# Masked cross attention: one PSUM bank for the scores, two for the values' outputs, and the work of a batch change in other steps

**Trace summary.** How to read it: one execution, slowest core, us unless ns; L and a number is a source line. 1 busy time by engine, 2 the same in 40 slices (tenths; PEclk the granted TensorE clock), 3 DMA queues, 4 the chain that set the end, 5 groups by cost and what they waited for, 6 DMA issues and landing times. The chain is left out here.

```text
span 1323.6 us, 22637 instructions
## 1 busy us (share of the span) xinstructions
PE 1229.8 (93%) x7864; PEld 995.9 (75%) x7864; DVE 732.5 (55%) x2184; ACT 667.2 (50%) x1668; POOL 533.0 (40%) x505
## 2 busy tenths in 40 slices
PE   5799987999999999789999999889999988999998
PEld 4676654667776776678888888679998977788885
DVE  5477644757758666453333333756666655633337
ACT  3676653656566566334444443466555643333333
POOL 3311005545544454235555554133322322455546
PEclk9999997999999999889999999999999998999999
DMA  7011101000000000411111110000000002333422
GB/s 245 21 37 31 32 12 49 1 1 1 1 1 1 1 1 1 146 61 48 48 48 48 48 48 1 22 0 1 1 1 1 1 1 84 112 112 111 123 69 96
DMA packets 43328, 55.27 MB, mean 42 GB/s; under 512 B 6592, under 2 KB 36032, under 8 KB 42976
## 3 DMA queue, kind: packets, MB, share of 16 engines
q1 hardware_dynamic: 43232, 54.03, 13.5%
HBM read 48.64 MB, written 1.18 MB: 38 GB/s over the span
## 5 line engine op out<-in xcount | busy, mean ns | idle before, releaser
L106 PE MATMUL ps<-c_hT,c_w_parts 128*128 128x512 f32 x768 | 181.2, 392 | 0.6 <-DVEq L1439 0.6
L106 PEld LDWEIGHTS ps<-c_hT,c_w_parts 128*128 128x128 f32 x768 | 143.1, 189 | 29.1 <-issue 0.7
L106 PE MATMUL ps<-e_hT,e_up 128*128 128x512 f32 x576 | 139.8, 395 | 0.1
L1495 POOL TENSOR_TENSOR c_act<-c_hidden,c_act 128x512 fp32r<-128x512 f32 x64 | 81.6, 1296 | 131.4 <-ACT c_act L1395 131.4
L1862 POOL TENSOR_TENSOR d_prob<-d_prob,d_inv 128x512 f32<-128x512 f32 x64 | 66.6, 1042 | 157.8 <-DVE d_inv L1817 157.6
L106 PEld LDWEIGHTS ps<-e_hT,e_up 128*128 128x128 f32 x576 | 109.1, 190 | 24.8 <-DVE e_hidden L2105 0.5
L1229 POOL TENSOR_TENSOR b_prob<-b_prob,b_inv 128x256 f32<-128x256 f32 (+1 forms) x128 | 103.6, 830 | 43.7 <-DVE b_inv L1094 43.6
L1177 ACT ACTIVATE b_prob<-b_prob,b_nmax 128x128 f32<-128x128 f32 (+1 forms) x256 | 113.4, 447 | 8.2 <-DVE b_nmax L1105 8.0
L1735 ACT ACTIVATE d_prob<-d_prob,d_nmax 128x256 f32<-128x256 f32 x128 | 64.4, 504 | 86.4 <-DVE d_nmax L1812 86.4
L1392 ACT ACTIVATE c_sil<-ps 128x512 f32<-128x512 f32 x64 | 38.4, 599 | 135.4 <-PE ps L106 135.4
L1435 DVE TENSOR_TENSOR c_hidden<-c_sil,ps 128x512 f32<-128x512 f32 x64 | 44.0, 688 | 110.9 <-ACT c_sil L1392 110.7
(11 more groups left out here) (327 smaller groups left out, 2826.2 us busy)
## 6 DMA issues: line engine op xcount, KB each, us to landing
c_w<-in_L_ffn_w SPq DMA_DIRECT2D x48, 256.0 KB, 3.1
e_raw<-in_e_blocks SPq DMA_DIRECT2D x24, 384.0 KB, 3.2
e_spread<-e_weights SPq DMA_DIRECT2D x16, 384.0 KB, 4.4
a_kz<-a_kT SPq DMA_DIRECT2D x128, 32.0 KB, 1.8
e_spread<-e_weights SPq DMA_DIRECT2D x16, 256.0 KB, 4.3
wq<-in_L_ffn_wq SPq DMA_DIRECT2D x1, 2048.0 KB, 11.5
wo<-in_L_ffn_wo SPq DMA_DIRECT2D x1, 2048.0 KB, 16.8
wq<-in_L_xattn_Wq SPq DMA_DIRECT2D x1, 2048.0 KB, 11.0
```

Source lines behind the costliest of these rows:

```text
L106: mm = pe.matmul(out, lhsT[a], rhs[b], start=start and n == 0, stop=stop and n == len(terms) - 1)
L1495: pool.tensor_tensor(act_in[:, n % 2, 1, a, :], hidden[:, n % 2, a, :], act_in[:, n % 2, 0, a, :].bitcast(F32), ALU.subtract).then_inc(s_a ...
```

**Old kernel.**

- Time, median of 3 runs: 1326.86 us (1326.84 to 1327.23)
- Profiled execution: time, span: 1325.39 us, 1323.6 us
- TensorE busy over the span: 1229.8 us, 93%
- VectorE, ScalarE, GpSimd busy over the span: 732.5, 667.2, 533.0 us
- The stage's loop in the trace, first scores to last exponential: about 864 to 1078 us
- 920 to 935 us: TensorE, VectorE, ScalarE busy, granted clock: 15.00, 9.73, 9.01 us, 1.00
- 935 to 974 us: the same: 36.14, 24.60, 22.29 us, 0.96

**Reference program.**

```python
q = (text_hidden @ Wq).reshape(B, T_text, N_HEADS, HEAD_DIM).transpose(0, 2, 1, 3)
k = (vision_tokens @ Wk) ...   # repeated for GROUPS = 2 query heads each
v = (vision_tokens @ Wv) ...
scores = jnp.einsum('bhtd,bhsd->bhts', q, k) / scale
scores = jnp.where(mask, scores, -jnp.inf)
attn = jnp.nan_to_num(jax.nn.softmax(scores, axis=-1), nan=0.0)
out = jnp.einsum('bhts,bhsd->bhtd', attn, v)
return out.transpose(0, 2, 1, 3).reshape(B, T_text, N_HEADS * HEAD_DIM) @ Wo
```

**Change tried.** Scores get one PSUM bank instead of two, and the freed bank becomes a second one for the values' outputs, used in turn. The layer norm of a finished batch is split into statistics, combination and one result per tile, each in an even step of its own; the work on the next context moves to even steps too. The mask is widened and turned into its additive form by GpSimd; VectorE's reduction over it comes after the weights are folded. The rest of the diff splits the norm's helpers accordingly.

```diff
+def vector_statistics(dve, n, src):
     for i in range(n.tiles):
         dve.bn_stats(n.st[:, i, :], src(i)).then_inc(n.step, 1)
+def vector_combined(dve, n, turn):
     first = turn * n.steps + n.tiles
     dve.wait_ge(n.step, first)
...
+def layernorm_combined(dve, n, turn):
+    vector_combined(dve, n, turn)
     dve.scalar_tensor_tensor(out=n.ve[:, :], ...).then_inc(n.var, 1)
...
-D_SCORE_BANKS = (0, 1)
+D_SCORE_BANKS = (0,)
...
-    AT_VARIANCE, AT_RESULT = AT_ADD + 1, AT_ADD + 4
+    AT_STATISTICS, AT_COMBINED, AT_RESULT = AT_ADD + 2, AT_ADD + 6, (AT_ADD + 10, AT_ADD + 12)
...
-        TRANS, VALS, QS, Y = (2, 3), 4, (5, 6), 7
+        TRANS, VALS, QS, Y = (2, 3), (1, 4), (5, 6), 7
...
                     pe.wait_ge(s_probT_rest, TPB * j + TPB)
-                    pe.wait_ge(s_o_rest, j)
+                    if j >= 2:
+                        pe.wait_ge(s_o_rest, j - 1)
                     for k in range(TPB):
-                        mm = split_matmul(pe, ps[:, VALS, :], ...
+                        mm = split_matmul(pe, ps[:, VALS[j % 2], :], ...
...
-                    b, r = divmod(s + 5, PER_BATCH)        # ScalarE: context
+                    b, r = divmod(s + 6, PER_BATCH)
...
-                dve.wait_ge(s_mask, 16)
-                dve.tensor_copy(mask[:, :, :], mask8[:, :, :]).then_inc(s_away, 1)
-                dve.wait_ge(s_away, 1)
-                dve.tensor_scalar(away[:, :, :], mask[:, :, :], -1.0, -NEG, ALU.add, ALU.mult).then_inc(s_away, 1)
-                dve.tensor_reduce(some[:, :], mask[:, :, :], AX.X, ALU.max).then_inc(s_some, 1)
...
                 for n in range(D_KV, D_KV + FOLDS):
                     fold(n)
+                dve.wait_ge(s_away, 1)
+                dve.tensor_reduce(some[:, :], mask[:, :, :], AX.X, ALU.max).then_inc(s_some, 1)
                 dve.wait_ge(s_some, 1)
...
-                    b, r = divmod(s + 6, PER_BATCH)        # VectorE: context
+                    b, r = divmod(s + 8, PER_BATCH)
...
-                    b, r = divmod(s + 4, PER_BATCH)        # VectorE: context_rest
+                    b, r = divmod(s + 2, PER_BATCH)
...
-                    b = ended(s, AT_VARIANCE)
+                    b = ended(s, AT_STATISTICS)
                     if b is not None:
                         dve.wait_ge(s_x, b + 1)
-                        layernorm_variance(dve, m.e_ln, lambda i: m.x[:, b * TPB + i, :], b)
-                    b = ended(s, AT_RESULT)
+                        vector_statistics(dve, m.e_ln, lambda i: m.x[:, b * TPB + i, :])
+                    b = ended(s, AT_COMBINED)
                     if b is not None:
-                        layernorm_result(dve, m.e_ln, ...)
+                        layernorm_combined(dve, m.e_ln, b)
+                    for i in range(TPB):
+                        b = ended(s, AT_RESULT[i])
+                        if b is not None:
+                            n, at = m.e_ln, b * TPB + i
+                            dve.wait_ge(n.rstd, b + 1)
+                            dve.tensor_scalar(h[:, at, :], m.x[:, at, :], n.mean[:, i:i + 1], n.r[:, i:i + 1], ...)
...
             def _(pool):
                 gpsimd_rstd(pool, ln, m, 0)
+                pool.wait_ge(s_mask, 16)
+                pool.tensor_copy(mask[:, :, :], mask8[:, :, :]).then_inc(s_away, 1)
+                pool.wait_ge(s_away, 1)
+                pool.tensor_scalar(away[:, :, :], mask[:, :, :], -1.0, -NEG, ALU.add, ALU.mult).then_inc(s_away, 1)
...
-                    b = ended(u + 1, AT_VARIANCE)
+                    b = ended(u + 1, AT_COMBINED)
```

More of the change, by code:

```diff
@@ L227, in __init__ @@
         self.step, self.var, self.rstd, self.done = (t.sem(f"{name}_{s}") for s in ("step", "var", "rstd", "done"))
-def vector_moments(dve, n, src, turn):
+def vector_statistics(dve, n, src):
     for i in range(n.tiles):
         dve.bn_stats(n.st[:, i, :], src(i)).then_inc(n.step, 1)
+def vector_combined(dve, n, turn):
     first = turn * n.steps + n.tiles
@@ L244, in vector_moments @@
     dve.wait_ge(n.step, first + 6)
+def vector_moments(dve, n, src, turn):
+    vector_statistics(dve, n, src)
+    vector_combined(dve, n, turn)
 def layernorm_variance(dve, n, src, turn):
-    vector_moments(dve, n, src, turn)
+    vector_statistics(dve, n, src)
+    layernorm_combined(dve, n, turn)
+def layernorm_combined(dve, n, turn):
+    vector_combined(dve, n, turn)
     dve.scalar_tensor_tensor(out=n.ve[:, :], in0=n.diff2[:, :], scalar=0.25, in1=n.half[:, :],
@@ L1672, in values @@
                     pe.wait_ge(s_probT_rest, TPB * j + TPB)
-                    pe.wait_ge(s_o_rest, j)
+                    if j >= 2:
+                        pe.wait_ge(s_o_rest, j - 1)
                     for k in range(TPB):
-                        mm = split_matmul(pe, ps[:, VALS, :], [vals[:, b % 2, r, k, :] for r in range(2)],
+                        mm = split_matmul(pe, ps[:, VALS[j % 2], :], [vals[:, b % 2, r, k, :] for r in range(2)],
                                           [probT[:, j % 3, r, k, :, :].rearrange("p a n -> p (a n)") for r in range(2)],
@@ L1751, in _ @@
                         act.wait_ge(s_pv, j + 1)
-                        act.activation(of_pair(j)[0], ps[:, VALS, :], ACT.Copy).then_inc(s_o, 1)
-                    b, r = divmod(s + 5, PER_BATCH)
+                        act.activation(of_pair(j)[0], ps[:, VALS[j % 2], :], ACT.Copy).then_inc(s_o, 1)
+                    b, r = divmod(s + 6, PER_BATCH)
                     if r == 0 and 1 <= b < BATCH:
@@ L1833, in _ @@
                         hi, lo = of_pair(j)
-                        dve.tensor_tensor(lo, ps[:, VALS, :], hi.bitcast(F32), ALU.subtract).then_inc(s_o_rest, 1)
-                    b, r = divmod(s + 6, PER_BATCH)
+                        dve.tensor_tensor(lo, ps[:, VALS[j % 2], :], hi.bitcast(F32), ALU.subtract).then_inc(s_o_rest, 1)
+                    b, r = divmod(s + 8, PER_BATCH)
                     if r == 0 and 1 <= b < BATCH:
                         context(b)
-                    b, r = divmod(s + 4, PER_BATCH)
+                    b, r = divmod(s + 2, PER_BATCH)
                     if r == 0 and 1 <= b < BATCH:
@@ L1846, in _ @@
                         dve.tensor_tensor(mine, ps[:, Y, :].rearrange("p (t n) -> p t n", t=TPB), mine, ALU.add).then_inc(s_x, 1)
-                    b = ended(s, AT_VARIANCE)
+                    b = ended(s, AT_STATISTICS)
                     if b is not None:
                         dve.wait_ge(s_x, b + 1)
-                        layernorm_variance(dve, m.e_ln, lambda i: m.x[:, b * TPB + i, :], b)
-                    b = ended(s, AT_RESULT)
+                        vector_statistics(dve, m.e_ln, lambda i: m.x[:, b * TPB + i, :])
+                    b = ended(s, AT_COMBINED)
                     if b is not None:
-                        layernorm_result(dve, m.e_ln, lambda i: m.x[:, b * TPB + i, :], lambda i: h[:, b * TPB + i, :], b)
+                        layernorm_combined(dve, m.e_ln, b)
[4 more added lines that the diff above has]
+                            dve.wait_ge(n.rstd, b + 1)
+                            dve.tensor_scalar(h[:, at, :], m.x[:, at, :], n.mean[:, i:i + 1], n.r[:, i:i + 1], ALU.subtract, ALU.mult)\
+                               .then_inc(n.done, 1)
                 dve.wait_ge(s_x, BATCH)
```

**Predicted.** It took the ring of VectorE and ScalarE, 6.57 us per pair, to bound the stage. Terms -2.4 - 1.1 - 0.5 + 2.0 + 0.3 = -1.7 us gave 1325.2 us, range 1319.5 to 1329.0 us.

**Outcome.** The edit saved 0.60% of the run time.

The changed kernel takes 1318.99 us (median of 4 runs, 1317.80 to 1320.79) against 1327.05 us before on the same chip: ratio 0.9940, 95% interval 0.9928 to 0.9951, so 8.1 us faster (6.5 to 9.6 us by the interval). The profiled execution took 1318.73 us, with a span of 1317.0 us where it was 1323.6 us.

What follows compares the result with a forecast made beforehand.

Steps and rivals of the forecast that it cites:

- the ring: VectorE and ScalarE's loop of maximum, exponential, copy of transposes, remainder: 6.57 us per pair, lengthened by work at any step's end.
- the drain: After the last unit: fewer short stalls like the 0.65 us at 1080.30 us, about 1.1 us faster by estimate.
- the start: First scores: with one bank each tile waits for the maximum before it, 1 us per pair over two pairs, 2 us slower.
- the mask: VectorE's set-up: the mask leaves it, but its reduction stands just ahead of the first context, about 0.3 us slower.
- The step that failed: Gains expected back outside the ring: 2.4 us at batch changes, 1.1 us in the drain, 0.5 us of slack.
- 0.8 us of slower matmuls: After a long stall TensorE's matmuls slow and VectorE waits: some 0.8 us in each of three batch changes, 2.4 us back.
- 0.5 us of slack: About half a microsecond of slack that TensorE gains once, counted as 0.5 us faster.
- Spread and not removed: The work of a batch change stays in full, so the 12.4 us of TensorE's waits were not expected back.
- The feared way to the slower side: At batch changes each delayed maximum holds the next scores: another microsecond each, 1329 us; 0.20 chance of slower by over 0.2%.
- 12.4 us of waits: TensorE's waits for the remainder of the previous pair's output, which the values' second bank removes without that time coming back.

**Why the prediction was wrong.**

The forecast was 1.7 us of gain, 1325.2 us, in a range from 1319.5 us; the kernel took 1318.99 us, 8.1 us less than before.

The main cause of the gain: three losses that the ring of VectorE and ScalarE does not contain went away, and one came. TensorE's long waits, above all the half clock that followed them, had cost 3.7 us between unit 10 and unit 40, the single bank for the values' outputs 3.2 us in the drain, and the third batch's norm 1.9 us ahead of the last unit; against them the single score bank costs 2.8 us at the start. A unit is one of the loop's 64 steps of work, stretches are measured between the starts of VectorE's maxima of the units named, in one profiled execution each, and the drain is what follows the last maximum, up to the next stage's transposes.

**Held: the ring.** The forecast said that VectorE and ScalarE form a ring of 6.57 us per pair of units, and that work at the end of any of VectorE's steps lengthens it, even or odd. After the change a pair takes 6.55 us. Twelve additions of 0.60 us at the ends of even steps made the changed kernel 7.7 us slower; the same twelve placed ahead of VectorE's 1.22 us wait for ScalarE made it 1.2 us slower, with ranges that overlap, and from unit 10 to 63 its trace is as long as without them (181.97 and 182.03 us). Spreading the work did not make it free.

**Held: the mask and, roughly, the start.** The set-up got 0.29 us longer where 0.3 us was forecast, and with the mask left as it was the kernel took 1319.45 us, the same. The single score bank costs the first ten units 2.84 us (24.11 to 26.95 us), forecast as 2.0 us: VectorE waits for the held scores 1.07, 1.00 and 1.00 us, in three pairs and not in two.

**The step that failed.** It is the one that listed what comes back outside the ring: 0.8 us of slower matmuls in each of three batch changes, 2.4 us, plus 1.1 us in the drain and 0.5 us of slack, 4.0 us together. The traces show 8.9 us inside the stage, in three places, and 1.4 us behind it, which the change may not have caused. With only the banks changed the kernel took 1323.81 us against 1327.41 us, with only the work spread 1323.27 us, so neither half makes the gain alone.

1. *The clock after long waits, from the first values on.* Before, TensorE waited 3.24, 2.16 and 2.19 us from 886, 959 and 1071 us on, and after each its granted clock fell to half. The windows of the kernel before (columns as stretch, length, busy time of PE, PEld, DVE, ACT, POOL, granted clock, DMA share, GB/s):

```profile
888.00:890.00 2.00, 0.72 (x3) 0.66 (x4) 1.90 (x7) 0.68 (x3) 0.02 (x1) 1.00 0.00 0
890.00:892.00 2.00, 2.00 (x8) 1.65 (x8) 0.88 (x2) 1.09 (x5) 1.02 (x1) 0.54 0.00 0
892.00:894.00 2.00, 2.00 (x12) 1.91 (x11) 0.93 (x6) 0.78 (x3) 0.31 (x1) 0.61 0.04 8
...
962.00:964.00 2.00, 2.00 (x8) 1.71 (x7) 1.03 (x3) 0.94 (x3) 0.87 (x1) 0.50 0.03 8
...
1076.00:1078.00 2.00, 2.00 (x12) 2.00 (x12) 1.48 (x7) 0.75 (x3) 0.28 (x1) 0.53 0.00 0
```

The changed kernel's windows over two of the same places:

```profile
962.00:964.00 2.00, 2.00 (x20) 2.00 (x19) 1.28 (x4) 0.69 (x3) 0.62 (x1) 1.00 0.03 8
...
1076.00:1078.00 2.00, 1.93 (x11) 1.34 (x10) 1.17 (x2) 1.76 (x5) 0.72 (x1) 1.00 0.00 0
```

At half clock TensorE falls behind the ring, and the ring then waits for it, so the price is paid after the stall. The first stall of the kernel before, where no batch changes, on TensorE, and then what VectorE waited behind it:

```profile
889.28 2.15 PE L106 MATMUL ps<-d_probT,d_vals 128*128 128x512 f32 x6 [3.24 <-DVE d_q_or_o_rest L1834]
```

```profile
892.76 0.42 DVE L1812 CUSTOM_DVE_ANT_0 d_prob<-ps,d_away 128x256 f32<-128x256 f32 x1 [0.68 <-PE ps L106]
...
897.49 0.42 DVE L1812 CUSTOM_DVE_ANT_0 d_prob<-ps,d_away 128x256 f32<-128x256 f32 x1 [0.77 <-PE ps L106]
```

The forecast priced this at the batch changes only and missed this stall, the longest: with two score banks TensorE had run ahead at the start and then met the single values' bank. From unit 10 to 24 the whole change gains 2.2 us, the banks alone 1.9 us, the spread alone nothing. From unit 24 to 40, the first batch change, it gains 1.5 us, and either half alone 1.3 to 1.4 us, since either shortens that stall. The second batch change gains 0.1 us instead of 0.8 us: its wait of 1.78 us at 1018 us left the clock at 1.00, and VectorE did not wait for TensorE there. The third had the slow matmuls, but made VectorE wait only 0.16 us.

That most of this is the clock, and not the waiting, is shown by the kernel before with those waits filled by repeated transposes: more work, no bank changed, 2.2 us faster (ratio 0.9984, 0.9973 to 0.9995), 2.6 us shorter in the first two stretches together, and none of VectorE's waits left (0.68 and 0.77 us above, 0.44 and 0.38 us at the first batch change). The other 1.1 us of the 3.7 us were not isolated.

The Trainium skill, in "TensorE: Matmul & The Clock Gate" under "HAM oscillation", describes this price: idle gaps between bursts of matmuls let the gate halve the clock, so the next burst starts cold. The trace agrees in kind, with 0.50 granted from 962 to 964 us behind a wait of 2.16 us.

2. *The drain, 3.2 us instead of 1.1 us.* Unit 63's maximum to the next stage's transposes took 20.99 us before and 17.83 us after; 17.84 us with the banks alone, 20.94 us with the spread alone. So it is the second values' bank. The forecast's 1.1 us is the sum of the three short waits of the last products with the values (0.65, 0.23 and 0.23 us). But the first of these products also started late. With one bank it has to wait until VectorE, in its program's order behind the last maximum, has made the remainder of the pair before (L1834):

```profile
1076.78 0.42 DVE L1812 CUSTOM_DVE_ANT_0 d_prob<-ps,d_away 128x256 f32<-128x256 f32 x1 [0.16 <-PE ps L106]
...
1079.47 0.68 DVE L1834 TENSOR_TENSOR d_q_or_o_rest<-ps,d_q_or_o 128x512 fp32r<-128x512 f32 x1
```

It started 1080.30 - 1076.78 = 3.52 us after the last maximum before, and 1075.95 - 1074.76 = 1.19 us after it with the change, which alone is 2.3 us.

3. *The norm of the third batch, 1.9 us, not in the forecast.* The combination and the results now stand 6, 10 and 12 steps behind the sum. For the third batch that is past the last unit, where VectorE has time: unit 56 to 63 takes 22.97 us instead of 24.89 us, 23.06 us with the spread alone. Those rows of the changed kernel's VectorE lie behind its last maximum at 1074.76 us:

```profile
1079.85 0.16 DVE L266 SCALAR_TENSOR_TENSOR e_ln_small<-e_ln_small 128x2 f32<-128x2 f32 x1
...
1086.68 0.41 DVE L1873 TENSOR_SCALAR inner<-x,e_ln_small 128x256 f32<-128x256 f32 x1
```

"Spread and not removed" was right for the first two batch changes and wrong for the third.

4. *The next stage, 1.4 us, not in the forecast and not shown to belong to the change.* From its first transposes to the end it takes 224.41 us instead of 225.83 us. Its first matmuls, the router's, ran at half clock throughout before (0.40 us each) and partly at full clock after (0.27 to 0.28 us); the clock stood at half for some 10 us there before and some 7 us after. With the banks alone the stage took 225.91 us, with the spread alone 224.24 us, but the kernel before with its waits filled, which has neither the banks nor the spread, took 224.35 us. So the spread is not needed for it; one execution of each kernel cannot tell what is, and the cause stays open.

The sum of the terms: +0.3 set-up, +2.8 start, -2.2, -1.5 and -0.1 to unit 56, -1.9 to the last unit, -3.2 drain, together -5.8 us, and with the -1.4 us of the next stage -7.2 us. The profiled execution reached the stage 0.6 us later, which gives the 6.6 us between the two spans; the medians lie 8.1 us apart, so some 2 us of the gain are not explained by terms shown to belong to the change. The forecast's 0.5 us of slack has no stretch in which it shows: from unit 40 to 56, where the clock was at 1.00 in both kernels, the gain is 0.1 us.

**The feared way to the slower side did not come.** Holding the next scores for a maximum at a batch change cost TensorE short waits of 0.2 to 0.5 us, and over the second batch change (unit 40 to 56) the kernel is 0.1 us shorter, not a microsecond longer. After the longest of the new waits, 1.40 us, the clock stayed at 1.00.

The Trainium skill, in "Perfetto Trace Analysis" under "Matmuls", advises rotating independent matmul groups through different PSUM banks, so that emptying one overlaps the next group's matmuls. The trace agrees both ways: the stream that got the second bank no longer has its 12.4 us of waits, and the one that gave it up costs 2.8 us at the start.

**What to carry to other kernels.**

When two engines have nearly the same period, look for what the chain behind them does not show: here TensorE's waits of 1.94 to 3.50 us in the loop were each followed by some three microseconds at half clock, while 13 waits of up to 1.40 us, 9.1 us in all, left the clock as it was. Give a scarce PSUM bank to the stream whose wait closes a loop through other engines, and look separately at the start and the drain, where the balance is another. Work that must be done on the engine whose ring sets the pace costs about its full length at the end of a step (7.7 us for twelve additions of 0.60 us) and next to nothing ahead of a wait for another engine that is longer than the work; past the last step it may cost nothing either.

**What the runs showed of the hardware.**

- The granted clock in these traces takes two levels: in windows of 1 us it is 1.00 or 0.50 (2.4 and 1.2 GHz), with values between only where it changes. In the loop it fell to 0.50 for some 3 to 4 us behind waits of 1.94, 2.16, 2.19, 3.24 and 3.50 us. A wait of 1.78 us was followed by 0.50 at 1072 us in the kernel with the banks alone, and by 1.00 at 1018 us in the kernel before, so the length of the wait alone does not decide it. At the next stage it fell behind three waits close together, of 1.27, 1.73 and 0.40 us, though no wait of up to 1.40 us in the changed kernel's loop was followed by a fall.
- More work on TensorE made the kernel faster: 13 repeated sets of four transposes in its long waits took 2.2 us off the median.
- The twelve additions of 512 elements per partition, whose operands and result lie in SBUF, take 0.67 to 0.68 us each on VectorE and delay the next instruction by 0.60 us.
